# Cross-attention scores as one float32 matmul a head, and five experts' weights moved in SBUF and in the load queue

## The chip, the cores and the metric

The kernel runs on the eight cores of one Trainium2 chip, in one launch. Each core computes one quarter of the tokens of one of two batches; nothing is sent between cores. The time is device microseconds of the slowest core, from launch to end. Lower is better.

## The reference

One layer of a perceiver: cross attention from 128 tokens to a context of 2048, self attention among the 128 tokens with a causal mask, and a mixture of eight experts (two a token) plus a shared one. Everything is float32.

```python
x = x + xattn(layernorm(x), ctx)     # 16 heads of 32; q = xn @ wq.T + bq, k, v from ctx
                                     # softmax(q k / sqrt(32), masked) v, then @ wo.T + bo
x = x + attn(layernorm(x))           # causal, 16 heads of 32, its own wq, wk, wv, wo
xt = layernorm(x)
c = top2(softmax(xt @ gate_w.T))
for e in range(8):                   # D = 512, hidden 512
    y += c[:, e] * ((silu(xt @ w1[e] + b1[e]) * (xt @ w3[e] + b3[e])) @ w2[e] + b2[e])
y += (silu(xt @ sw1 + sb1) * (xt @ sw3 + sb3)) @ sw2 + sb2
x = x + y
```

## The kernel before

The program is written engine by engine: each engine's block holds its instructions in the order in which they run, and semaphores (`wait_ge`, `then_inc`) join the engines. There is no scheduler; what stands in the block is the order.

**Start.** SyncE (`sp`) and ScalarE (`act`) each issue transfers into a queue of their own. The context comes in four chunks of 512 columns. To multiply in float32r with enough precision, the context, `wk` and `wv` are each split into a high part (a cast, ScalarE or VectorE) and a low part (a subtraction), and a product is three float32r matmuls (`three_products`, L532). `first_keys` (L555) makes the keys of chunk 0 in the four banks of `S`. Queries come from `project_queries` (`plain`, L538, float32).

**Cross attention.** A group `g` is one chunk and four heads, sixteen groups in all. On TensorE a group is: `scores(g)` (L614), `times_v(g - 1)` (L640), a tile of the next chunk's values and one of its keys (L532), and the transposes of four heads' probabilities (L624). Keys and queries are held as a high and a low part, and the scores of a group are twelve float32r matmuls: three products of four heads. A head has 32 rows, so the four heads stand on four row tiles of 32 by 128 and write four banks. VectorE adds the mask and takes the minimum (`lowest`, L1184; the queries are negated), ScalarE takes the exponential (L1014), both in the ring `prob` of `PR = 8` slots, so two groups deep. The transposed probabilities go to `pt`, `PG = 2` groups deep. In groups 12 to 14 (`AHEAD`) the next group's scores stand between the second and the third transposes.

**Experts.** After the self attention come four pairs of experts (`up`, L862; `down`, L898) and the shared expert, number 8 (`last_up`, L878; `last_down`, L909). An up load is two transfers of 1024 KB, a down load one. Nine experts share seven slots: experts 7 and 8 go to the slots of 0 and 1. Slots lie in SBUF over buffers of earlier stages: an `ExitStack` that is closed gives its space to the next tensors, so a slot can be loaded only when the earlier stage is done with that space, and SyncE waits for that before it issues the load. All expert loads are in SyncE's one queue, in the order of its block.

Of the kernel before, what the change touches and what calls it, by code (L numbers as in the profile page):

```python
# [5 lines left out]
F32 = mybir.dt.float32  # L6
# [32 lines left out]
PR = 8  # L39
PG = 2  # L40
# [55 lines left out]
def perceiver_kernel(nc, x, ctxT, mask, xwT, awT, rows, own_row, smalls,  # L96
# [3 lines left out]
    with ctx:  # L100
# [75 lines left out]
        swv = sb("swv", [P, IC, D])  # L176
# [8 lines left out]
        w_up2 = sb("w_up2", [P, 2, IC, D])  # L185
# [8 lines left out]
        swo = sb("swo", [P, IC, D])  # L194
        w_down2 = sb("w_down2", [P, IC, D])
# [11 lines left out]
        k_hi = sb("k_hi", [P, IC, CK], F32R, keys)  # L207
        k_lo = sb("k_lo", [P, IC, CK], F32R, keys)
        masked = sb("masked", [P, S2], F32, keys)
        keys.close()  # L210
        w_slot4 = sb("w_slot4", [P, 3, IC, D])
# [11 lines left out]
        q_hi = sb("q_hi", [P, IC, T], F32R, att)  # L223
        q_lo = sb("q_lo", [P, IC, T], F32R, att)
# [3 lines left out]
        wq_a = prob[:, 0:4, :]  # L228
        x_a = prob[:, 4:5, :]
        xn_a = prob[:, 5:6, :]  # L230
        xnT_a = prob[:, 6, :].rearrange("p (c t) -> p c t", c=IC)
        q_raw = prob[:, 7, :].rearrange("p (c t) -> p c t", c=IC)
# [36 lines left out]
        w_up = [w_slot0[:, 0:2], w_slot1[:, 0:2], w_up2, w_up3, w_slot4[:, 0:2], w_slot5[:, 0:2], w_up6]  # L269
        w_down = [w_slot0[:, 2], w_slot1[:, 2], w_down2, w_down3, w_slot4[:, 2], w_slot5[:, 2], w_down6]  # L270
# [19 lines left out]
        q_hi_made, q_made = sem("q_hi_made"), sem("q_made")  # L290


        k0_mm, k_hi_out, k0_out = sem("k0_mm"), sem("k_hi_out"), sem("k0_out")
# [29 lines left out]
        w2_in = [sem(f"w2_in{n}") for n in range(SLOTS)]  # L323
# [22 lines left out]
        def home(g, h):  # L346
            return prob[:, (g * HPC + h) % PR, :]

# [16 lines left out]
        def _(sp):  # L365
# [4 lines left out]
            def load_down(e):  # L370
                sp.dma_start(w_down[e % SLOTS][:, :, :], w2[e]).then_inc(w2_in[e % SLOTS], 16)
# [7 lines left out]
            for ic in (1, 3):  # L379
                sp.dma_start(wv_raw[:, ic], xwT[2][:, ic]).then_inc(wv_in[ic], 16)  # L380
            sp.dma_start(small[:, :], smalls).then_inc(small_in, 16)
            sp.dma_start(wq_a[:, 0:2], xwT[0][:, 0:2]).then_inc(wq_in, 16)
# [9 lines left out]
            load_expert(1)  # L392

# [23 lines left out]
            load_expert(4)  # L417
# [3 lines left out]
            load_up(5)  # L421
# [10 lines left out]
            load_down(6)  # L432

# [93 lines left out]
        def _(pe):  # L527
# [65 lines left out]
            def project_queries():  # L593
                pe.wait_ge(wq_in, 32)
                wait_out(pe, ("X",))
                for oc in range(IC):
                    mm = plain(shared(("Q",))[:, oc * P:(oc + 1) * P],
                               lambda ic: wq_a[:, ic, oc * P:(oc + 1) * P], lambda ic: xnT_a[:, ic, :])
                mm.then_inc(ring_mm, 1)


            def scores(g):
                c, j = divmod(g, IC)
                if g == 0:
                    pe.wait_ge(q_made, 1)
                    pe.wait_ge(k0_out, IC)
# [12 lines left out]
            def transposes(g, h):  # L619
# [3 lines left out]
                for t in range(KTC):  # L623
                    mm = nc.tensor.transpose(shared(use)[:, t * P:(t + 1) * P], home(g, h)[:, t * P:(t + 1) * P], ident[:, :])  # L624
# [3 lines left out]
            def times_v(g):  # L628
# [8 lines left out]
                for t in range(KTC):  # L637
                    for h in range(HPC):
                        rows, head = slice(h * HD, (h + 1) * HD), j * HPC + h
                        mm = nc.tensor.matmul(O[rows, j * T:(j + 1) * T], v[:, c % 2, t, head * HD:(head + 1) * HD],  # L640
                                              pt[:, g % PG, h, t, :], start=(t == 0), stop=(t == KTC - 1))
# [251 lines left out]
            def down(e):  # L893

                pe.wait_ge(w2_in[e % SLOTS], 16 * (e // SLOTS + 1))
                pe.wait_ge(gT_out, e // 2 + 1)
                for j in range(FC):
                    mm = nc.tensor.matmul(O[j * OWN:(j + 1) * OWN, :], gT[:, e // 2 % 2, j, e % 2, :],  # L898
                                          w_down[e % SLOTS][:, j, :], start=(e == 0), stop=(e == NE - 2))
                mm.then_inc(y_mm, 1)  # L900

            def last_down():

                e = NE - 1
                pe.wait_ge(w2_in[e % SLOTS], 16 * (e // SLOTS + 1))
                pe.wait_ge(gT_out, EPAIRS + 1)
                for j in range(FC):
                    for c in range(FC):
                        nc.tensor.matmul(TP[c * OWN:(c + 1) * OWN, 2, 0:P], gT[:, EPAIRS % 2, j % 2, j // 2, :],  # L909
                                         w_down[e % SLOTS][:, j, c * P:(c + 1) * P], start=False, stop=False)  # L910
# [51 lines left out]
        def _(act):  # L962
# [11 lines left out]
            def first():  # L974
                for ic in range(IC):
                    act.dma_start(wk_raw[:, ic], xwT[1][:, ic]).then_inc(wk_in[ic], 16)  # L976
                act.dma_start(x_a, x.rearrange("b t d -> t b d")).then_inc(x_in, 16)
                act.wait_ge(consts, 2)
                nc.scalar.activation(spare[:, 0:1], epsc[:, 0:1], ACT.Sqrt)
                for ic in (0, 2):  # L980
                    act.dma_start(wv_raw[:, ic], xwT[2][:, ic]).then_inc(wv_in[ic], 16)
                for ic in range(IC):
# [5 lines left out]
                    if ic == 1:  # L988
                        act.dma_start(wq_a[:, 2:4], xwT[0][:, 2:4]).then_inc(wq_in, 16)
# [5 lines left out]
                for j in range(IC):  # L995
                    act.wait_ge(k0_mm, j + 1)
                    nc.scalar.activation(k_hi[:, j, :], S[:, j, :], ACT.Identity,
                                         bias=bias_x[:, 1, j:j + 1]).then_inc(k_hi_out, 1)
# [3 lines left out]
                wait_out(act, ("Q",))  # L1002
                nc.scalar.copy(q_hi[:, :, :], q_raw).then_inc(q_hi_made, 1)
# [6 lines left out]
            def exps(g, h):  # L1010
# [3 lines left out]
                nc.scalar.activation(home(g, h), home(g, h), ACT.Exp, bias=nmx[:, c, head:head + 1], scale=-1.0,  # L1014
                                     accum_out=den[:, c, head:head + 1]).then_inc(exp_done, 1)

            def probabilities_out(g, h):
                use = ("T", g, h)
                wait_full(act, use)
                if g >= PG:  # L1020
                    act.wait_ge(pv_mm, g - PG + 1)
                out_done(use, nc.scalar.copy(pt[:, g % PG, h].rearrange("p t q -> p (t q)"), shared(use)))  # L1022

# [87 lines left out]
        def _(dve):  # L1111
# [10 lines left out]
            def first():  # L1122
# [21 lines left out]
                for j in range(IC):  # L1144
                    dve.wait_ge(k_hi_out, j + 1)
                    nc.vector.scalar_tensor_tensor(k_lo[:, j, :], S[:, j, :], bias_x[:, 1, j:j + 1], f32(k_hi[:, j, :]),
                                                   ALU.add, ALU.subtract).then_inc(k0_out, 1)
                values_out(0, 0)
                wait_full(dve, ("Q",))
                for oc in range(IC):  # L1150
                    i = nc.vector.tensor_scalar(q_raw[:, oc, :], shared(("Q",))[:, oc * P:(oc + 1) * P],
                                                bias_x[:, 0, oc:oc + 1], -SC, ALU.add, ALU.mult)
                out_done(("Q",), i)
                dve.wait_ge(q_hi_made, 1)
                nc.vector.tensor_tensor(q_lo[:, :, :], q_raw, f32(q_hi[:, :, :]), ALU.subtract).then_inc(q_made, 1)
# [11 lines left out]
            def keys_out(c, j):  # L1167
# [3 lines left out]
                nc.vector.tensor_scalar(k_hi[:, j, :], shared(use), bias_x[:, 1, j:j + 1], None, ALU.add).then_inc(k_hi_out, 1)  # L1171
                dve.wait_ge(k_hi_out, IC * c + j + 1)
                out_done(use, nc.vector.scalar_tensor_tensor(k_lo[:, j, :], shared(use), bias_x[:, 1, j:j + 1],  # L1173
                                                             f32(k_hi[:, j, :]), ALU.add, ALU.subtract))

            def lowest(g, h):
# [5 lines left out]
                if g >= PR // HPC:  # L1182
                    wait_full(dve, ("T", g - PR // HPC, h))
# [301 lines left out]
```

## Time and profile before

| what | value |
|---|---|
| median of 3 runs | 236.24 us |
| the runs | 234.08, 258.72, 236.24 us |
| the profiled execution's own time | 234.88 us |
| its span, on the slowest core (6) | 233.1 us |
| TensorE busy | 221.1 us, 95% of the span |
| VectorE, ScalarE, GpSimd busy | 122.3, 112.4, 32.1 us |
| share of TensorE in the chain that ended last | 86%, DMA 7% |
| loaded from HBM by one core | 43.56 MB |

The span runs from the first to the last instruction of one core; the execution's own time is 1.8 us longer. Busy time of an engine says little by itself; what counts is which engine the others wait for in each stage. In the rows PE is TensorE, PEld its weight loads, DVE VectorE, ACT ScalarE, POOL GpSimd, SP SyncE; a q behind a name (SPq) is the issue of transfers. A float32 matmul leaves two records, a float32r one leaves one. PEclk is the granted clock as a share of full speed. "issue" stands where the engine waited for nothing that the profile shows.

### The profile page before, as it was taken

To read this page: it belongs to the slowest core of one execution; us is meant where nothing else is said; L and a number is where in the kernel's file an instruction comes from. 1 tells how busy PE (TensorE), PEld (TensorE's weight loads), DVE (VectorE), ACT (ScalarE), POOL (GpSimd) and SP (SyncE) were. 2 spreads that over 40 slices of the span, in tenths; PEclk is the share of its full clock that TensorE was granted. 3 is DMA by queue.
4 is the path that set the end of the run, shared out by engine and by line. 5 is a ranking of instruction groups with operands and counts; after the bars stand their busy time and mean duration, and the time that the engine had idled before them with its cause. 6 is when DMAs were issued, how large, how long until landed. Compare 5 with 4: busy or idle time off the path is not lost.

```text
span 233.1 us, 4944 instructions; the slowest of 8 cores (227.3 to 233.1 us)
## 1 busy us (share of the span) xinstructions
PE 221.1 (95%) x1944; PEld 158.1 (68%) x1944; DVE 122.3 (52%) x303; ACT 112.4 (48%) x257; POOL 32.1 (14%) x64
## 2 busy tenths in 40 slices
PE   7599999999999999999999999988899989996995
PEld 7488978787787787877778777767666855321232
DVE  0376773647536465375663755779975345322041
ACT  1446782638366363574643626568863256111020
POOL 1000072001240000408400000013660000000000
PEclk9799999999999999999999999999999999888688
DMA  4999993992000592000091000499989999999950
GB/s 92 220 299 331 340 315 118 271 304 122 0 3 0 177 283 83 3 0 0 3 284 80 1 0 3 136 283 314 342 251 302 325 333 337 335 353 332 343 211 14
DMA packets 8297, 43.95 MB, mean 189 GB/s; under 512 B 937, under 2 KB 1193, under 8 KB 3666
## 3 DMA queue, kind: packets, MB, share of 16 engines
q1 hardware_dynamic: 7122, 41.27, 55.1%
q10 hardware_dynamic: 1152, 2.36, 3.7%
q8 instruction: 16, 0.26, 0.4%
q14 instruction: 7, 0.06, 0.1%
HBM read 43.56 MB, written 0.07 MB: 187 GB/s over the span
## 4 chain that ended last, share of the span: by engine, by line
PE 86%; DMA 7%; ACTq 2%; ACT 2%; issue 1%; DVE 0%; SPq 0%; DVEq 0%
PE TP L532 35%; PE TP L624 12%; PE O L640 7%; DMA w_slot<-w 7%; PE S L614 6%; PE S L555 5%; PE S L862 4%; PE TP L538 3%; PE O L673 2%; PE O L898 2%; PE S L666 2%; ACTq L976 2%; PE TP L750 1%; PE S L878 1%; PE TP L650 1%
## 5 line engine op out<-in xcount | busy, mean ns | idle before, releaser
L1014 ACT ACTIVATE prob<-prob,nmx 128x512 f32<-128x512 f32 x64 | 45.5, 713 | 12.3 <-DVE nmx L1184 12.1
L1022 ACT COPY pt<-TP 128x512 f32<-128x512 f32 x46 | 25.6, 587 | 48.4 <-PE TP L624 48.1
L1184 DVE CUSTOM_DVE_ANT_0 prob<-S,masked 128x512 f32<-128x512 f32 x64 | 40.6, 687 | 3.7 <-PE S L614 3.7
L624 PE MATMUL TP<-ident,prob 128*128 128x128 f32 x256 | 33.3, 273 | 0.0
L624 PEld LDWEIGHTS TP<-ident,prob 128*128 128x128 f32 x256 | 29.5, 140 | 4.6 <-issue 0.9
L458 POOL TENSOR_TENSOR c_lo<-craw,c_hi 128x512 fp32r<-128x512 f32 x12 | 15.2, 1296 | 90.6 <-ACT c_hi L972 90.6
L532 PE MATMUL TP<-wv_hi,c_hi 128*128 128x512 f32 x64 | 26.6, 416 | 0.0
L532 PE MATMUL TP<-wv_lo,c_hi 128*128 128x512 f32 x64 | 25.1, 392 | 0.0
L532 PE MATMUL TP<-wv_hi,c_lo 128*128 128x512 f32 x64 | 25.1, 391 | 0.0
L1171 DVE TENSOR_SCALAR k_hi<-TP,small 128x512 fp32r<-128x512 f32 x12 | 9.0, 750 | 30.4 <-PE TP L532 30.4
L1165 DVE TENSOR_TENSOR v<-TP,v_bias 128x512 f32<-128x512 f32 x16 | 11.1, 691 | 19.2 <-PE TP L532 19.2
L532 PE MATMUL TP<-c_hi,wk_hi 128*128 128x512 f32 x48 | 20.0, 417 | 0.0
L640 PE MATMUL O<-pt,v 128*32 128x128 f32 x512 | 17.3, 275 | 2.3 <-ACT pt L1022 2.3
L532 PE MATMUL TP<-c_hi,wk_lo 128*128 128x512 f32 x48 | 18.9, 393 | 0.0
L532 PE MATMUL TP<-c_lo,wk_hi 128*128 128x512 f32 x48 | 18.8, 391 | 0.0
L640 PEld LDWEIGHTS O<-pt,v 128*32 128x32 f32 x512 | 13.1, 109 | 7.5 <-DVE k_lo L1173 4.4
L532 PEld LDWEIGHTS TP<-wv_hi,c_hi 128*128 128x128 f32 x64 | 12.0, 188 | 4.9 <-issue 2.4
L862 PE MATMUL S<-w_slot,x3T 128*32 128x512 f32 x80 | 14.2, 694 | 0.0
L532 PEld LDWEIGHTS TP<-wv_hi,c_lo 128*128 128x128 f32 x64 | 12.0, 188 | 2.8
L532 PEld LDWEIGHTS TP<-wv_lo,c_hi 128*128 128x128 f32 x64 | 12.0, 188 | 2.1
L1398 DVE TENSOR_TENSOR hid<-S,up_bias 128x512 f32<-128x512 f32 (+1 forms) x5 | 3.2, 637 | 18.2 <-PE S L862 17.3
L862 PE MATMUL S<-w_up,x3T 128*32 128x512 f32 x48 | 10.2, 723 | 2.5 <-DMA w_slot<-w 2.5
(213 smaller groups left out, 316.0 us busy)
## 6 DMA issues: line engine op xcount, KB each, us to landing
w_slot<-w SPq DMA_DIRECT2D x18, 1024.0 KB, 16.8
w_up<-w SPq DMA_DIRECT2D x6, 1024.0 KB, 15.3
craw<-ctxT SPq DMA_DIRECT2D x3, 1024.0 KB, 7.1
w_down<-w SPq DMA_DIRECT2D x3, 1024.0 KB, 13.0
up_bias<-eb SPq DMA_DIRECT2D x1, 1152.0 KB, 23.5
wk_raw<-xwT ACTq DMA_DIRECT2D x4, 256.0 KB, 10.8
craw<-ctxT SPq DMA_DIRECT2D x4, 256.0 KB, 10.2
wo_x<-xwT SPq DMA_DIRECT2D x1, 1024.0 KB, 10.3
```

The lines of the kernel that those rows point to most:

```text
L458: nc.gpsimd.tensor_tensor(c_lo[c % CS][:, ic], craw[c % CS][:, ic], f32(c_hi[c % CS][:, ic]), ALU.subtract).then_inc(c_made[c], 1)
L532: mm = nc.tensor.matmul(out_ap, l, r, start=(ic == 0 and n == 0), stop=(ic == IC - 1 and n == 2))
L555: mm = nc.tensor.matmul(S[:, j, :], w[:, ic, j * P:(j + 1) * P], c[:, ic, :], start=(ic == 0 and n == 0), stop=(ic == IC - 1 and n == 2))
L614: mm = nc.tensor.matmul(S[:, h, :], q[rows, j, :], k[rows, j, :], start=(q is q_hi and k is k_hi), stop=(q is q_lo))
L624: mm = nc.tensor.transpose(shared(use)[:, t * P:(t + 1) * P], home(g, h)[:, t * P:(t + 1) * P], ident[:, :])
L640: mm = nc.tensor.matmul(O[rows, j * T:(j + 1) * T], v[:, c % 2, t, head * HD:(head + 1) * HD], pt[:, g % PG, h, t, :], start=(t == 0), sto ...
L862: mm = nc.tensor.matmul(S[row:row + OWN, p, :], x3T[:, ic, :], w_up[(2 * p + i) % SLOTS][:, k, ic, :], start=(ic == 0), stop=(ic == IC - 1))
L1014: nc.scalar.activation(home(g, h), home(g, h), ACT.Exp, bias=nmx[:, c, head:head + 1], scale=-1.0, accum_out=den[:, c, head:head + 1]).the ...
L1022: out_done(use, nc.scalar.copy(pt[:, g % PG, h].rearrange("p t q -> p (t q)"), shared(use)))
L1165: out_done(use, nc.vector.tensor_tensor(v[:, c % 2, t, :], shared(use), v_bias[:, :], ALU.add))
L1171: nc.vector.tensor_scalar(k_hi[:, j, :], shared(use), bias_x[:, 1, j:j + 1], None, ALU.add).then_inc(k_hi_out, 1)
L1184: nc.vector.tensor_tensor_reduce(home(g, h), S[:, h, :], masked[:, c * CK:(c + 1) * CK], 1.0, HUGE, ALU.add, ALU.min, nmx[:, c, head:head ...
```

## The change

Keys and queries are no longer split. `k` and `q` are float32, and `scores` has four float32 matmuls a group, one a head on its row tile. The low parts, their instructions and their semaphores go. The keys of chunk 0 leave `S` through ScalarE (two) and VectorE (two). The rings are halved: `prob` has one group's four slots, `pt` one group. With the space freed, expert 2 gets up and down buffers that no earlier stage uses, and experts 7 and 8 get down buffers of their own (`w_down7`, `w_down8`, over `swv` and `swo`); expert 5 and the down weights of 4 lie over other stages than before. SyncE loads expert 2 right behind expert 1, the down weights of 4 and the up weights of 5 where those of expert 2 were, and the down weights of 7 and 8 after the self values and the output projection, ahead of the up weights of 7 and 8. At the start SyncE issues x, all of `wv` and all of `wq`; ScalarE issues `wk` alone.

```diff
-PR = 8
-PG = 2
...
+        w_up4 = sb("w_up4", [P, 2, IC, D])
+        w_down2 = sb("w_down2", [P, IC, D])
...
-        prob = sb("prob", [P, PR, CK], F32, probs)
-        pt = sb("pt", [P, PG, HPC, KTC, P], F32, probs)
+        prob = sb("prob", [P, HPC, CK], F32, probs)
+        pt = sb("pt", [P, HPC, KTC, P], F32, probs)
         probs.close()
-        w_slot5 = sb("w_slot5", [P, 3, IC, D])
         w_down3 = sb("w_down3", [P, IC, D])
+        w_down5 = sb("w_down5", [P, IC, D])
+        w_up2 = sb("w_up2", [P, 2, IC, D])
...
             load_expert(1)
+            load_expert(2)
...
-            load_down(2)
+            load_down(4)
...
-            load_up(2)
             load_up(3)
+            load_up(5)
...
-            load_expert(4)
+            load_up(4)
 
             sp.wait_ge(pv_mm, GROUPS)
             load_down(3)
-            load_up(5)
             load_down(5)
...
             load_down(6)
+            sp.wait_ge(sv_mm, 1)
+            load_down(7)
+            sp.wait_ge(oproj2_mm, 1)
+            load_down(8)
...
-            for e in range(SLOTS, NE):
-                sp.wait_ge(y_mm, e - SLOTS + 1)
-                load_down(e)
...
-                for q, k in ((q_hi, k_hi), (q_hi, k_lo), (q_lo, k_hi)):
-                    for h in range(HPC):
-                        rows = slice(h * HD, (h + 1) * HD)
-                        mm = nc.tensor.matmul(S[:, h, :], q[rows, j, :], k[rows, j, :],
-                                              start=(q is q_hi and k is k_hi), stop=(q is q_lo))
+                for h in range(HPC):
+                    rows = slice(h * HD, (h + 1) * HD)
+                    mm = nc.tensor.matmul(S[:, h, :], q[rows, j, :], k[rows, j, :], start=True, stop=True)
...
-                if g >= PG:
-                    act.wait_ge(pv_mm, g - PG + 1)
+                if g > 0:
+                    act.wait_ge(pv_mm, g)
...
-                nc.vector.tensor_scalar(k_hi[:, j, :], shared(use), bias_x[:, 1, j:j + 1], None, ALU.add).then_inc(k_hi_out, 1)
-                dve.wait_ge(k_hi_out, IC * c + j + 1)
-                out_done(use, nc.vector.scalar_tensor_tensor(k_lo[:, j, :], shared(use), bias_x[:, 1, j:j + 1],
-                                                             f32(k_hi[:, j, :]), ALU.add, ALU.subtract))
+                out_done(use, nc.vector.tensor_scalar(k[:, j, :], shared(use), bias_x[:, 1, j:j + 1], None, ALU.add))
...
-                if g >= PR // HPC:
-                    wait_full(dve, ("T", g - PR // HPC, h))
+                if g > 0:
+                    wait_full(dve, ("T", g - 1, h))
```

What the order of TensorE's instructions is at the first group's scores, before (values of chunk 0 stand on both sides; x4 is one a head):

```order
L532 MATMUL TP<-wv_hi,c_lo0 128x512
L614 MATMUL S<-k_hi,q_hi 128x512 x4
L614 MATMUL S<-k_lo,q_hi 128x512 x4
L614 MATMUL S<-k_hi,q_lo 128x512 x4
L532 MATMUL TP<-wv_hi,c_hi0 128x512
L532 MATMUL TP<-wv_lo,c_hi0 128x512
```

And after:

```order
L536 MATMUL TP<-wv_lo,c_hi0 128x512
L536 MATMUL TP<-wv_hi,c_lo0 128x512
L618 MATMUL S<-k,q 128x512 x4
L536 MATMUL TP<-wv_hi,c_hi0 128x512
L536 MATMUL TP<-wv_lo,c_hi0 128x512
```

Three rows of four became one row of four; what stands around them is as before, in all sixteen groups.

SyncE's queue from the keys of chunk 3 to the end of the loads, before (w13 is an up load, w2 a down load; `w_slot0` and `w_slot1` take experts 7 and 8 here):

```order
L371 DMA w_down2<-w2 128x2048
L368 DMA w_up2<-w13 128x2048 x2
L368 DMA w_up3<-w13 128x2048 x2
...
L368 DMA w_up6<-w13 128x2048 x2
L371 DMA w_down6<-w2 128x2048
L368 DMA w_slot0<-w13 128x2048 x2
L368 DMA w_slot1<-w13 128x2048 x2
L371 DMA w_slot0<-w2 128x2048
L371 DMA w_slot1<-w2 128x2048
```

And after, from the loads behind chunk 2 of the context on:

```order
L394 DMA craw0<-ctxT 128x2048
L370 DMA w_slot1<-w13 128x2048 x2
L373 DMA w_slot1<-w2 128x2048
L370 DMA w_up2<-w13 128x2048 x2
L373 DMA w_down2<-w2 128x2048
...
L373 DMA w_down4<-w2 128x2048
L370 DMA w_up3<-w13 128x2048 x2
L370 DMA w_up5<-w13 128x2048 x2
...
L373 DMA w_down6<-w2 128x2048
L373 DMA w_down7<-w2 128x2048
```

Expert 2's loads moved from behind the cross attention to a place early in it, and the down loads of 7 and 8 (the latter is the next row) from the end of the queue to ahead of the two last up loads.

ScalarE's first instructions, before:

```order
L976 DMA wk_raw<-xwT 128x512 x4
L977 DMA prob<-x 128x512
L979 ACT_TABLE_LOAD
L979 ACTIVATE spare<-epsc 128x1
L981 DMA wv_raw<-xwT 128x512 x2
L984 CAST c_hi<-craw 128x512 x2
```

And after:

```order
L979 DMA wk_raw<-xwT 128x512 x4
L981 ACT_TABLE_LOAD
L981 ACTIVATE spare<-epsc 128x1
L984 CAST c_hi<-craw 128x512 x2
L987 CAST wk_hi<-wk_raw 128x512
```

The transfers of x and `wv` that stood ahead of ScalarE's first cast are gone from its block; SyncE issues them.

## Rows read from the trace of the kernel before

**Rows 1.** Cores: span and mean granted TensorE clock.

```profile
core 0: 230.9 us, clock 0.993
...
core 6: 233.1 us, clock 0.962
core 7: 228.6 us, clock 0.977
```

**Rows 2.** Chain of core 6 by time: start us, us, what.

```profile
42.49 0.91 PE S L614 x8
...
163.57 0.90 PE S L614 x10
...
195.69 3.49 PE S L862 x31
...
199.57 16.15 DMA w_slot<-w
...
215.85 4.68 PE S L862 x24
```

**Rows 3.** Timeline of core 6, pair 3: start us, us, what.

```profile
215.85 0.68 PE L862 MATMUL S<-w_up,x3T 128*32 128x512 f32 x1 [2.46 <-DMA w_slot<-w]
...
215.87 0.72 PE L862 MATMUL S<-w_slot,x3T 128*32 128x512 f32 x1
...
216.36 0.77 PE L862 MATMUL S<-w_up,x3T 128*32 128x512 f32 x1
```

**Rows 4.** Stretches of core 6: busy us (count) by engine, clock, DMA.

```profile
31.00:147.00 116.00, 115.99 (x984) 91.16 (x984) 63.98 (x146) 60.88 (x145) 20.53 (x33) 1.00 0.31 98
...
168.00:196.00 28.00, 27.37 (x295) 18.83 (x297) 14.67 (x52) 14.02 (x37) 4.66 (x8) 1.00 0.96 309
196.00:216.00 20.00, 17.54 (x149) 5.19 (x145) 5.91 (x19) 4.23 (x8) 0.00 (x0) 0.86 1.00 340
216.00:233.00 17.00, 14.74 (x146) 5.40 (x141) 3.32 (x6) 1.95 (x5) 0.00 (x0) 0.75 0.52 186
```

**Rows 5.** Timeline of core 6, the start.

```profile
8.46 0.62 ACT L984 CAST c_hi<-craw 128x512 fp32r<-128x512 f32 x1 [1.82 <-issue]
...
9.13 2.07 PE L555 MATMUL S<-c_hi,wk_hi 128*128 128x512 f32 x4 [2.67 <-ACT c_hi L984]
...
10.55 0.62 ACT L984 CAST c_hi<-craw 128x512 fp32r<-128x512 f32 x1 [1.47 <-DMA craw<-ctxT]
...
10.79 0.34 ACTq L989 DMA_DIRECT2D prob<-xwT  x1
...
24.68 3.73 PE L538 MATMUL TP<-prob 128*128 128x128 f32 x32
...
31.07 0.19 PEld L614 LDWEIGHTS S<-k_hi,q_hi 32*128 32x128 f32 x4 [0.35 <-DVE q_lo L1155]
```

**Rows 6.** Timeline of core 6, second group of scores.

```profile
42.42 0.51 PE L614 MATMUL S<-k_hi,q_hi 32*128 32x512 f32 x4
42.76 0.41 PE L614 MATMUL S<-k_lo,q_hi 32*128 32x512 f32 x4
42.99 0.41 PE L614 MATMUL S<-k_hi,q_lo 32*128 32x512 f32 x4
43.33 1.08 PE L640 MATMUL O<-pt,v 128*32 128x128 f32 x32
```

**Rows 7.** Transfers: count, KB each, median us to landing.

```profile
prob<-xwT ACTq DMA_DIRECT2D x1, 512.0 KB, 13.0
```

**Rows 8.** Timeline of core 6, SyncE in the experts.

```profile
205.00 1.38 SPq L371 DMA_DIRECT2D w_slot<-w  x2
```

**Rows 9.** Chain of core 7 by time, pair 3.

```profile
212.93 3.15 PE S L862 x24
```

**Rows 10.** Waits of core 0: us in total, times, longest.

```profile
PE S L878 <- DMA w_slot<-w: 2.5, 1, 2.5
...
PE S L862 <- DMA w_slot<-w: 1.8, 1, 1.8
```

More of the change, by code:

```diff
@@ L175, in perceiver_kernel @@
         w_down6 = sb("w_down6", [P, IC, D])
-        swv = sb("swv", [P, IC, D])
+        down7 = ExitStack()
+        swv = sb("swv", [P, IC, D], F32, down7)
+        down7.close()
+        w_down7 = sb("w_down7", [P, IC, D])
         raw = ExitStack()
@@ L193, in perceiver_kernel @@
         proj.close()
-        swo = sb("swo", [P, IC, D])
-        w_down2 = sb("w_down2", [P, IC, D])
+        down8 = ExitStack()
+        swo = sb("swo", [P, IC, D], F32, down8)
+        down8.close()
+        w_down8 = sb("w_down8", [P, IC, D])
+        w_down4 = sb("w_down4", [P, IC, D])
         raw = ExitStack()
@@ L322, in perceiver_kernel @@
         w13_in = [sem(f"w13_in{n}") for n in range(SLOTS)]
-        w2_in = [sem(f"w2_in{n}") for n in range(SLOTS)]
+        w2_in = [sem(f"w2_in{e}") for e in range(NE)]
         h_mm, h_out, silu_made, g_made, gT_mm, gT_out, y_mm, y_out = (
@@ L378, in _ @@
                 sp.dma_start(craw[0][:, ic], ctxT[0, 0][:, ic]).then_inc(c0_in[ic], 16)
-            for ic in (1, 3):
+            sp.dma_start(x_a, x.rearrange("b t d -> t b d")).then_inc(x_in, 16)
+            for ic in range(IC):
                 sp.dma_start(wv_raw[:, ic], xwT[2][:, ic]).then_inc(wv_in[ic], 16)
             sp.dma_start(small[:, :], smalls).then_inc(small_in, 16)
-            sp.dma_start(wq_a[:, 0:2], xwT[0][:, 0:2]).then_inc(wq_in, 16)
+            sp.dma_start(wq_a, xwT[0]).then_inc(wq_in, 16)
             sp.dma_start(v_bias[:, :], rows[1]).then_inc(v_bias_in, 16)
@@ L640, in times_v @@
                         mm = nc.tensor.matmul(O[rows, j * T:(j + 1) * T], v[:, c % 2, t, head * HD:(head + 1) * HD],
-                                              pt[:, g % PG, h, t, :], start=(t == 0), stop=(t == KTC - 1))
+                                              pt[:, h, t, :], start=(t == 0), stop=(t == KTC - 1))
                 mm.then_inc(pv_mm, 1)
@@ L898, in down @@
                     mm = nc.tensor.matmul(O[j * OWN:(j + 1) * OWN, :], gT[:, e // 2 % 2, j, e % 2, :],
-                                          w_down[e % SLOTS][:, j, :], start=(e == 0), stop=(e == NE - 2))
+                                          w_down[e][:, j, :], start=(e == 0), stop=(e == NE - 2))
                 mm.then_inc(y_mm, 1)
@@ L909, in last_down @@
                         nc.tensor.matmul(TP[c * OWN:(c + 1) * OWN, 2, 0:P], gT[:, EPAIRS % 2, j % 2, j // 2, :],
[L910 removed]
+                                         w_down[e][:, j, c * P:(c + 1) * P], start=False, stop=False)
                 pe.wait_ge(y_copied, 1)
@@ L994, in first @@
                 act.wait_ge(small_in, 16)
-                for j in range(IC):
+                for j in (0, 2):
                     act.wait_ge(k0_mm, j + 1)
-                    nc.scalar.activation(k_hi[:, j, :], S[:, j, :], ACT.Identity,
-                                         bias=bias_x[:, 1, j:j + 1]).then_inc(k_hi_out, 1)
+                    nc.scalar.activation(k[:, j, :], S[:, j, :], ACT.Identity,
+                                         bias=bias_x[:, 1, j:j + 1]).then_inc(k0_out_act, 1)
                 act.wait_ge(mask_in, 16)
@@ L1143, in first @@
                 dve.wait_ge(small_in, 16)
[L1144 to L1147, printed above, removed]
+                for j in (1, 3):
+                    dve.wait_ge(k0_mm, j + 1)
+                    nc.vector.tensor_scalar(k[:, j, :], S[:, j, :], bias_x[:, 1, j:j + 1], None,
+                                            ALU.add).then_inc(k0_out_dve, 1)
                 values_out(0, 0)
```

67 lines of the change are left out of this document (27 added, 40 removed).

## The prediction

> **What bounds the kernel now.** I read the list of cores first [rows 1]: the profiled core is core 6, 233.1 us, whereas core 0 at 230.9 us has a higher granted clock. Then the chain of work that ended last, in order of time [rows 2]. From about 9 us to 199 us it is TensorE almost without a break: it returns sixteen times to the group of score matmuls L614, 0.91 us at the second group and 0.90 us at the last. So in the cross attention every microsecond of TensorE counts, and what VectorE, ScalarE and GpSimd do beside it does not. At 199.57 us the chain leaves TensorE: 16.15 us of a weight transfer, then 4.68 us of up-projections. That transfer is the up weights of expert 7 (counted from 0, two experts a pair), requested when the up-projection of pair 0 has freed their slot. TensorE is not idle for 16 us meanwhile; it works through pairs 1 and 2. What it loses is in the timeline [rows 3]: 2.46 us idle before pair 3, ended by the transfer. The stretches [rows 4] show why the transfer is late: the DMA engines are 96% to 100% busy from 168 us to 216 us, at 309 to 340 GB/s. One load of 1024 KB (1.05 MB) therefore costs about 3.2 us in that queue. The tail is bound by transfers that were queued late, though by a small margin. At the start, the timeline [rows 5] shows ScalarE issuing transfers before its first cast, TensorE waiting 2.67 us for that cast, and the first scores waiting for the query split.
>
> **The scores.** Before, a group has three rounds of four matmuls, each round four heads on four row tiles at once. The rounds start at 42.42, 42.76 and 42.99, and the next instruction starts at 43.33 [rows 6]: a middle round takes 0.23 us, and the first and last have 0.11 us more where the tile shape changes. Sum 0.91 us, of which 0.22 is the two borders. After, there is one round of four float32 matmuls. No row shows a float32 matmul on row tiles. The nearest rows in type and size are the expert's up-projections, float32, 512 columns, four column tiles: a float32 matmul leaves two records, and in [rows 3] four matmuls, of two experts in turn, start between 215.85 and 215.87, and the first of the second records about 0.5 us later (at a lowered clock, [rows 4]). So four tiles run together there, too. At full clock sixteen of them take 3.49 us [rows 2], 0.87 us for a round of four. The nearest rows in tile shape are the float32r scores themselves, and there the four row tiles also run together. I take 0.87 + 0.22 = 1.09 us less some rounding, that is 0.17 us more a group, and 16 x 0.17 = **+2.7 us**, all of it on TensorE's path. From below: without the borders 0.87 against 0.91, 16 x -0.04 = -0.6 us. From above, if each of the four heads ran alone: see the first rival.
>
> The Trainium skill speaks against this edit: "FP8 and Floating Point Precision", section TensorE Precision Notes, says that true FP32 takes four passes through the array. With the float32r round of the row as one pass, four passes are 4 x 0.23 = 0.92 us, and the sum would be 16 x (0.92 + 0.22 - 0.91) = +3.7 us instead of +2.7. The rows of the up-projections agree in kind: 0.87 us is 3.8 rounds of 0.23.
>
> **What goes with the split.** VectorE loses twelve instructions that made the low part of the keys, and the query and first-key splits shrink. None of these stands on the chain in the sixteen groups, so I put them at 0 there; the cover is TensorE's own row of work. Only at the start is one of them waited for: the first scores' weight load waits 0.35 us for the low part of the queries [rows 5]. That goes, since the queries' eviction now ends before the second value tile does.
>
> **The halved rings.** The minimum of head h in group g now waits until the same head's transposes of group g-1 are done, and the copies of transposed probabilities wait for the previous group's product with the values. Both are earlier than what the waiting instruction needs anyway: on TensorE the product of group g-1 stands ahead of the transposes of group g, and the scores of group g stand behind all transposes of g-1. The exception is groups 12 to 14, where the next group's scores go between the second and third transposes; there VectorE takes the copy of head 2 before heads 1 to 3, so head 3's transposes, next in TensorE's queue, are done by then. Behind such a wait the minima, exponentials and transposes would queue. I cost it at 0, with +1 us as the bound if each of the three groups lost about 0.3 us.
>
> **The start.** ScalarE no longer issues x, half of the value weights and half of the query weights. In [rows 5] its first cast starts at 8.46 after 1.82 us of which the profile shows no wait; TensorE starts its keys at 9.13. Once ScalarE is free the cast is bound by its transfers alone, and the second cast (10.55, at the end of a wait for the transfer) is not moved. What limits the gain is further on: the query projection starts at 24.68, and the second half of the query weights was issued at 10.79 and takes 13.0 us [rows 5, 7], so it lands at 23.8. The bytes requested ahead of that landing are the same after the change (keys' and values' inputs and weights, x, query weights), so TensorE can gain 0.9 us before the query projection and 0.35 us behind it: **-1.3 us**. The bounds: -2.2 if the weights land sooner on one queue; +1 if SyncE, which now issues eleven transfers up to the query weights in place of eight, brings them later.
>
> **The experts' weights.** Expert 2's three loads (3 x 1024 KB) leave the late queue for the stretch behind 38 us; the down weights of expert 4 take the place of those of expert 2. The down weights of experts 7 and 8 get buffers of their own and are requested ahead of the two last up weights; before, they were issued at 205.00 behind them [rows 8]. So ahead of expert 7's up weights there are three loads less and two more: one load, 3.2 us sooner. On core 6 they would arrive at about 215.7 - 3.2 = 212.5, while TensorE is ready at 215.85 - 2.46 = 213.4. The wait goes, 2.5 us. With it goes the lowered clock behind it: the next 24 records take 4.68 us on core 6 [rows 2] and 3.15 us on core 7 [rows 9], which entered that pair without a wait, so 1.5 us more. Tail: **-4.0 us**, with TensorE itself the next limit, and 0.9 us of margin. On core 0 the waits are 1.8 and 2.5 us [rows 10]; 3.2 us of their 4.3 go. The bounds for the tail: -2.5 to -4.7. The extra loads behind 38 us go to a stretch with 98 GB/s on average [rows 4], behind the context chunk in the same queue, and nothing waits for them.
>
> **Sum.** +2.7 - 1.3 - 4.0 = -2.6 us. The profiled execution took 234.88 us, so 232.3 us. The runs shown have a median of 236.24 and a fastest of 234.08; the profiled one lies between them, and I keep it as the base.
>
> **Rivals.**
> 1. *The row tiles do not overlap in float32.* The two records of one head share a row tile. If they must start in order, head after head, a head overlaps the next by one record only: five steps of 0.43 us (half of 0.87), 2.15 us and the borders, 2.37 us a group, 1.46 more, 16 x 1.46 = +23.4; time 234.9 + 23.4 - 5.3 = 253 us, slower. It decides the sign once a group takes more than 1.25 us. For it: no row shows float32 on row tiles. Against it: [rows 3], where the second records do not come between those of other tiles. Chance 0.08. The Trainium skill, "TensorE: Matmul & The Clock Gate", Part 3, says that matmuls keep strict program order in start and end; taken literally for the two records this is the rival, and the column-tile rows do not bear that out.
> 2. *The tail gives little.* The weights come sooner but TensorE's own work in the tail is longer: cores 6 and 7 have a granted clock below full there, 0.86 on core 6 from 196 to 216 us and 0.75 behind it [rows 4], and core 7 ended at 228.6 us [rows 1] with its pairs back to back. If the slowest core is one that had no wait, only +2.7 - 1.3 remain, or less if the start gains nothing: 235 to 238, say 236 us. Chance 0.17.
> 3. *All of it goes well.* The round costs 0.90 us, the start gives 2 us, the tail 4.5 and the clock stays up: 234.9 - 0 - 2 - 4.5 = 228.4 us. Chance 0.13.
>
> The forecast itself has 0.62. A measurement of this kernel tells about 2% from no change, 4.7 us here. Forecast and rival 2 lie within it, save 0.08 of the forecast's spread on the fast side and 0.02 of rival 2's on the slow one. Faster 0.21, same 0.69, slower 0.10. For the range I leave out rival 1 and the outermost part of rivals 2 and 3: from the sum with the cheap scores (-0.6 - 1.3 - 4.0 = -5.9) at 229.0 to rival 2's 236.5.
>
> **What would show it.** A score group from its first start to the next instruction: 1.05 to 1.1 us right, under 0.95 or over 1.3 wrong. The query projection should start near 23.8 on a core that starts like core 6, ended by its weights, and no wait for a query split should stand before the first scores. In the tail TensorE's wait for the experts' weights should be under 1 us on every core, the DMA engines free before 218 us, and the chain all TensorE behind 196 us. The prediction is wrong if the sixteen score groups change the middle stretch by more than 4 us, if TensorE waits for minima or copies in groups 12 to 15, or if the start is later.

## The result and the profile after

The changed kernel takes 232.27 us (median of four runs, 231.95 to 232.74), the kernel before 234.08 to 236.24 beside it; the ratio is 0.9868, 95% interval 0.9819 to 0.9918, so about 3.1 us less (1.9 to 4.3). That is 1.3%, inside the 2% within which the prediction counted a time as the same. Medians and ranges here are of the undisturbed runs alone, and so are the ratios. The profiled execution took 232.45 us, with 230.7 us on its slowest core, core 6 again.

The cores, as in [rows 1] (span, mean granted TensorE clock):

```profile
core 0: 230.4 us, clock 1.000
core 1: 230.0 us, clock 0.993
...
core 6: 230.7 us, clock 0.993
core 7: 225.6 us, clock 1.000
```

The chain of core 6 by time, as in [rows 2], is TensorE from 20.83 us to the end. A score group is 1.07 us (0.91 and 0.90 before), expert pair 3 takes 2.58 us where its first piece took 4.68, and no transfer stands in the tail. At the front stands one, of the context:

```profile
2.11 14.12 DMA craw<-ctxT
20.83 4.35 PE S L559 x12
...
34.23 1.07 PE S L618 x8
...
169.06 1.07 PE S L618 x8
...
201.37 6.04 PE S L865 x55
...
217.02 2.58 PE S L865 x24
```

The timeline of core 6 at a score group, as in [rows 6]: one round from 45.63 to the next instruction at 46.70.

```profile
45.63 1.14 PE L618 MATMUL S<-k,q 32*128 32x512 f32 x8
46.70 1.07 PE L643 MATMUL O<-pt,v 128*32 128x128 f32 x30
```

Its timeline at pair 3, as in [rows 3]: no idle time ahead of the first record, which starts when the down-projections before it end.

```profile
215.10 1.92 PE L901 MATMUL O<-w_down,gT 128*32 128x512 f32 x16
216.84 0.59 PE L865 MATMUL S<-w_up,x3T 128*32 128x512 f32 x1
216.85 0.59 PE L865 MATMUL S<-w_slot,x3T 128*32 128x512 f32 x1
```

The stretches of core 6, cut as in [rows 4] (busy us and count for TensorE, its weight loads, VectorE, ScalarE, GpSimd; granted clock, DMA share, GB/s). In the tail the clock is 1.00 and 0.99 where it was 0.86 and 0.75, and in the last stretch the DMA engines are 0.22 busy in place of 0.52. The middle stretch, to which expert 2's weights have moved, has 131 GB/s in place of 98, at no visible cost.

```profile
31.00:147.00 116.00, 116.00 (x925) 87.31 (x924) 55.54 (x136) 60.83 (x145) 20.64 (x33) 1.00 0.37 131
...
196.00:216.00 20.00, 19.91 (x220) 8.31 (x224) 7.26 (x27) 6.56 (x14) 0.00 (x0) 1.00 1.00 341
216.00:233.00 17.00, 12.31 (x158) 4.91 (x150) 4.07 (x7) 2.19 (x6) 0.00 (x0) 0.99 0.22 91
```

SyncE on core 6, as in [rows 8]: the three last down weights go ahead of the up weights of experts 7 and 8.

```profile
189.92 7.62 SPq L373 DMA_DIRECT2D w_down<-w  x3
204.87 2.56 SPq L370 DMA_DIRECT2D w_slot<-w  x4
```

Two cores do not fit. Core 1 waited in the tail, for expert 8's up weights (waits, as in [rows 10]; cores 4 and 5 waited 0.8 and 0.7 us, the other five not at all):

```profile
PE S L881 <- DMA w_slot<-w: 2.3, 1, 2.3
```

And core 6 started late. Its timeline, as in [rows 5], has the first cast 1.0 us sooner (7.48 against 8.46) and the keys 0.7 us sooner (8.46 against 9.13), but then the projection of the queries at 27.76, 3.1 us later than before (24.68). The second block has SyncE's issue of the query weights, at 13.51; before, ScalarE issued their second half at 10.79.

```profile
7.48 0.62 ACT L984 CAST c_hi<-craw 128x512 fp32r<-128x512 f32 x1 [1.20 <-DMA craw<-ctxT]
...
8.46 1.17 PE L559 MATMUL S<-c_hi,wk_hi 128*128 128x512 f32 x4 [1.13 <-DVE wk_hi L1120]
...
20.17 0.66 PE L592 MATMUL TP<-ident,prob 128*128 128x128 f32 x4 [2.00 <-DVE prob L1115]
20.58 1.95 PE L559 MATMUL S<-c_hi,wk_hi 128*128 128x512 f32 x4
...
27.76 3.73 PE L542 MATMUL TP<-prob,pt 128*128 128x128 f32 x32
```

```profile
13.51 0.64 SPq L385 DMA_DIRECT2D pt<-xwT  x1
```

In place of one wait of 2.67 us TensorE waits piece by piece, the last time 2.00 us for the normalised x; behind that four matmuls take 1.95 us where four took 1.17, and the row of the stretch 20 to 23 us has the granted clock at 0.62, that is for most of it at the lower level of 1.2 GHz:

```profile
20.00:23.00 3.00, 2.83 (x10) 2.35 (x11) 2.24 (x5) 1.50 (x3) 0.00 (x0) 0.62 0.92 262
```

By core 6 alone the sum would read: start +3.1 us (first scores at 34.2 against 31.1), first to last score start +2.3 (135.3 against 133.0), and from the first up-projection to the end of the span 29.5 us in place of 37.6, -8.1; together -2.7 (spans 233.1 and 230.7: -2.4, the rest lies between the stretches). Over all eight cores it reads otherwise: the mean of the first score starts goes from 31.0 to 31.6 us, the middle by +2.3 on each core, and the mean tail from 34.3 to 30.3 us, -4.0. Which of the two is the change, and which is the one profiled execution, the experiments had to tell.

One more row of the kernel before bears on this: core 7, which waited for no weights, in the stretches of [rows 4].

```profile
196.00:216.00 20.00, 20.00 (x165) 5.78 (x157) 5.85 (x18) 3.91 (x6) 0.00 (x0) 0.86 1.01 343
216.00:233.00 17.00, 10.29 (x126) 4.40 (x122) 3.32 (x6) 1.95 (x5) 0.00 (x0) 0.81 0.38 133
```

Its granted clock fell as core 6's did, to 0.86 and 0.81, and from its first up-projection to the end it took 33.5 us; core 6 of the changed kernel, with no wait and the clock at 0.99 to 1.00, took 29.5. So 4.0 us of core 7's time went with the lowered clock alone.

### The profile page after: what moved, and what is told of

It reads as the page before. It is cut to its first block, busy times and chain, and to the rows that moved or that the text cites. A ratio compares the mean times of both kernels' runs of the same rounds, so it can differ in the third digit from the quotient of the medians.

```text
span 230.7 us, 4805 instructions; the slowest of 8 cores (225.6 to 230.7 us)
## 1 busy us (share of the span) xinstructions
PE 219.9 (95%) x1880; PEld 155.0 (67%) x1880; DVE 111.1 (48%) x288; ACT 110.4 (48%) x254; POOL 32.0 (14%) x64
## 4 chain that ended last, share of the span: by engine, by line
PE 89%; DMA 6%; DVE 2%; ACT 1%; issue 1%; SPq 1%; DVEq 0%
PE TP L536 36%; PE TP L627 12%; PE S L618 7%; PE O L643 7%; PE S L865 6%; DMA craw<-ctxT 6%; PE O L901 3%; PE TP L542 3%; PE O L676 2%; PE S L559 2%; PE S L669 2%; PE TP L753 1%; PE TP L653 1%; PE TP L892 1%; ACT pt L1018 1%; PE S L881 1%
## 5 line engine op out<-in xcount | busy, mean ns | idle before, releaser
L1018 ACT COPY pt<-TP 128x512 f32<-128x512 f32 x46 | 25.5, 586 | 48.6 <-PE TP L627 48.2
L627 PEld LDWEIGHTS TP<-ident,prob 128*128 128x128 f32 x256 | 29.5, 140 | 5.7 <-issue 1.7
L1165 DVE TENSOR_SCALAR k<-TP,small 128x512 f32<-128x512 f32 x12 | 9.0, 751 | 30.5 <-PE TP L536 30.5
L618 PE MATMUL S<-k,q 32*128 32x512 f32 x128 | 18.2, 640 | 0.0
L1183 DVE COPY pt<-TP 128x512 f32<-128x512 f32 x18 | 12.3, 681 | 0.0
L1010 ACT ACTIVATION_READ_ACCUMULATOR prob<-prob,nmx 128x1 f32 x64 | 11.9, 186 | 0.0
```

What stands on the lines that cost most here:

```text
L1010: nc.scalar.activation(home(h), home(h), ACT.Exp, bias=nmx[:, c, head:head + 1], scale=-1.0, accum_out=den[:, c, head:head + 1]).then_inc( ...
L1018: out_done(use, nc.scalar.copy(pt[:, h].rearrange("p t q -> p (t q)"), shared(use)))
L1165: out_done(use, nc.vector.tensor_scalar(k[:, j, :], shared(use), bias_x[:, 1, j:j + 1], None, ALU.add))
L1183: out_done(use, nc.vector.tensor_copy(pt[:, h].rearrange("p t q -> p (t q)"), shared(use)))
```

## The experiments

Eleven runs followed, ten of edited kernels and one of the changed kernel again. "Tail" is from the first up-projection to the end of the span, "middle" from the start of the first score record to the start of the last. Ratios are to the kernel before, run in the same set. The questions: does the start cost or give; is it the loads' place in the queue that gave the tail; what is in a score group.

**Start undone.** The changed kernel with the first transfers issued as before.

```diff
-  (SyncE) x; wv 0..3; small; wq whole
+  (SyncE) wv 1, 3; small; wq first half
+  (ScalarE) x; wv 0, 2; after the second key cast: wq second half
```

> The changed kernel with the first transfers issued as before: ScalarE again issues x, value-weight rows 0 and 2 and the second half of the query weights; all else as changed. Theory A (the start got later because SyncE, with every first transfer in its own block, issues the query weights at 13.5 us in place of 8.4 and 10.8): first scores 1 to 2.5 us sooner on the slow cores than in the changed kernel, time 230 to 231.5 us. Theory B (the late start of the changed profile is only the spread of the first transfers from run to run): first scores on the mean of the cores within 0.5 us of the changed kernel, time 232 to 232.7 us.

Measured: 233.56 us (231.82 to 234.07), ratio 0.9897 (0.9813 to 0.9981). This is above both ranges expected. Undoing it did not bring the 3.1 us back: the time is, if anything, longer, by 0.7 us by the ratios. First scores of the cores at 28.7 to 34.8 us, mean 31.8; tail 29.8 on the mean, with waits for weights of 0.2 to 0.7 us on three cores. So a start as late as core 6's comes with the old order, too.

**Scores alone.** The kernel before with unsplit keys and queries, nothing else.

```diff
-  for q, k in ((q_hi, k_hi), (q_hi, k_lo), (q_lo, k_hi)): 4 matmuls
+  4 matmuls of q, k in float32
```

> The kernel before with one part of the change alone: unsplit keys and queries and four float32 matmuls a group; rings, start and loads as before. Theory A (a group's scores cost 0.17 us more, all on TensorE's path, 16 x 0.17 = 2.6 us, less 0.35 us for the query split at the start): time 2 to 2.6 us over the kernel before, ratio 1.009 to 1.011, middle stretch 2.6 us longer. Theory B (the middle's loss is made up elsewhere, because the later end of the attention leaves the late loads more time before they are waited for): the tail's wait shrinks by what the middle loses and the time is within 0.7 us of the kernel before.

Measured: 238.19 us (237.37 to 239.16), ratio 1.0120 (1.0038 to 1.0203): +2.8 us. The middle is 135.2 to 135.4 us on every core, and the tail waits for the experts' weights as before the change (1.0 to 3.4 us on one expert pair or expert, on every core).

**Loads back.** The changed kernel with the five experts' weights requested as before.

```diff
-  expert 2 after expert 1; down 7 and 8 ahead of up 7 and 8
+  up 2 and down 2 late; down 7 and 8 behind, in freed slots
```

> The changed kernel with SyncE's expert loads queued and released as before (expert 2 behind the cross attention, down weights of 7 and 8 last, behind their waits); buffers, scores and start as changed. Theory A (the earlier loads are what shortens the tail): TensorE's waits for weights in the tail come back, 2 to 4.5 us by core, and the time is 3 to 5 us over the changed kernel, 235 to 237 us. Theory B (the tail is shorter because TensorE's clock did not fall to 0.81 on cores 6 and 7, which was chance): time within 1.5 us of the changed kernel, clocks near 1.00 on all cores.

Measured: 236.39 us (235.43 to 237.13), ratio 1.0039 (1.0002 to 1.0077), 4.1 us above the changed kernel. Tail 33.5 us on the mean, and the wait that the change was to remove is there again. The granted clocks of the cores are 0.985 to 1.000, so it is not a lowered clock as on cores 6 and 7 before. Core 1:

```profile
PE S L864 <- DMA w_slot<-w: 3.0, 1, 3.0
```

**Split scores with early loads.** The halved rings free 16 KB a partition even with split keys and queries, so this is the kernel before with the halved rings, expert 2's up weights early and down 7 and 8 ahead of up 7: two loads less ahead of up 7, two more.

> The kernel before (split keys and queries, twelve float32r matmuls, ScalarE issuing as before) with rings halved, and with the loads moved as far as the space allows: expert 2's up weights behind expert 1, its down weights with the up weights of 4, down weights of 7 and 8 in buffers of their own ahead of the last up weights. Theory A (scores +2.6, loads -4, start no gain): the loads' gain without the scores' cost, 1 load of 1024 KB later than in the changed kernel, time 228.5 to 230.5 us. Theory B (the halved rings cost with float32r scores, or the clock decides the tail): 231.5 to 233 us.

Measured: 236.49 us (233.29 to 236.77), ratio 1.0011 (0.9945 to 1.0078). Both expectations missed. The middle is 133.0 to 133.6 us with rings of half the length, so the rings cost nothing; but the tail kept its waits, the longest on core 7:

```profile
PE S L872 <- DMA w_slot<-w: 3.8, 1, 3.8
```

I had counted the loads moved early and not those put in front. Net none is moved ahead of expert 7's up weights, and nothing is gained; in the changed kernel it is one (three less, two more).

**Down weights behind.** The last kernel with down 7 and 8 requested behind up 7 and 8: now up 7 has two loads less ahead of it.

```diff
-  load_down(7); load_down(8); then load_up(7); load_up(8)
+  load_up(7); load_up(8); then load_down(7); load_down(8)
```

> The split-score kernel with halved rings of the run before (expert 2's up weights requested early, 236.8 us), with one change: the down weights of experts 7 and 8 are requested behind the up weights of experts 7 and 8 instead of ahead of them, still in buffers of their own. Theory A (a load's place in the one late queue, about 3.2 us a place, sets the tail; ahead of expert 7's up weights there are now two loads less than in the kernel before): the waits for expert 7's up weights go from 1.3 to 3.8 us to under 0.5, the tail from the first up-projection to the end of the span is 29 to 31 us on every core, and the time is that of the changed kernel less the dearer scores, 232.3 - 2.7 = 229.6; I expect 229 to 231 us. Theory B (the changed kernel gained because the last down weights no longer wait for buffers that the down-projections free): the down weights are late instead, and the time stays at 236 to 237 us.

Measured: 231.95 us (230.64 to 233.05), ratio 0.9843 (0.9766 to 0.9920): 4.5 us less than the same kernel with the down weights ahead (4.0 by the ratios), and 1 us above the range expected. No core waits for expert 7; for expert 8 three wait 1.1 to 1.9 us and a fourth 0.5. The stretches of core 1 point at the reason: the queue runs dry, 0.74 busy from 200 to 208 us.

```profile
200.00:208.00 8.00, 8.00 (x77) 2.79 (x73) 3.68 (x15) 2.69 (x6) 0.00 (x0) 1.00 0.74 269
```

The up weights of experts 7 and 8 cannot be requested before the slots of experts 0 and 1 are free. SyncE's timeline on core 1:

```profile
202.98 3.25 SPq L376 DMA_DIRECT2D w_slot<-w  x4
```

**The same order in the changed kernel.**

> The changed kernel with one edit: the down weights of experts 7 and 8 behind the up weights of experts 7 and 8 in the queue. Theory A: expert 7's up weights come three loads sooner than before the change in place of one; TensorE is the limit of the tail already, so at most core 1's 2.3 us wait goes, and the time stays at 231.5 to 232.5 us. Theory B (the gain needs the last down weights early): waits of 1 us and more for them, 233.5 to 236 us.

Measured: 232.72 and 232.75 us, ratio 0.9880 (0.9796 to 0.9963), waits for experts' weights of 0.2 to 0.5 us on two cores and none on the others, tail 29.7 on the mean: the same time as the changed kernel. With one load sooner TensorE was already the limit there; two more give nothing.

**Start alone.** The kernel before with the changed kernel's issue order at the start.

> The kernel before with the change at the start alone: SyncE issues x, all value weights and the query weights in one piece, ScalarE only the key weights; scores split, rings whole, experts' weights as before. Theory A (as predicted, -1.3 us): 234.4 to 235.3 us, first scores near 30 us on the mean of the cores (31.0 before). Theory B (the later issue of the query weights eats the earlier first cast; the differences of single cores in the profiles are chance): 235.6 to 236.6 us. Theory C (the +3.1 us of the slowest core in the profiles are the change's doing): 237 to 239 us and first scores at 32 us or later on the mean.

Measured: 233.52 us (233.22 to 233.80), ratio 0.9913 (0.9854 to 0.9973): -2.0 us, below every range expected. The first scores start at 30.9 us on the mean of the cores, 31.0 before, so the profile shows less of it than the times. On core 5 TensorE waited for nothing from 5 to 35 us and the first scores started at 27.6; on core 4, with three waits, at 34.0. The wait that the prediction names is on core 6:

```profile
PE TP L539 <- DMA prob<-xwT: 1.3, 1, 1.3
```

**Both put together.** The kernel with the down weights behind, and this start.

> The split-score kernel with the down weights behind (as in the first run of this set) and the changed kernel's start. If the terms add up: 229.6 us plus what the start alone gives, so 228.3 us by the predicted -1.3, 229.6 by nothing, 231 to 232 if the start costs 1 to 3 us. Tail 29 to 31 us on every core in each case, score groups 0.9 us.

Measured: 231.20 us (230.79 to 231.75), ratio 0.9826 (0.9742 to 0.9910); 0.4 us less, by the ratios, than without the new start, and 2.9 us above the sum by the predicted -1.3, 1.6 above the sum with nothing for the start; that sum had 229.6 for the kernel that measured 231.95. This start does not fill the queue at 200 us, and that was still missing.

**Expert 7 into free buffers.** To keep the queue from running dry, expert 7's up weights go where the self-attention's value and output weights were, which are free before pair 0 has run; the last down weights go into expert 0's slot.

```diff
+  after the self values: load_up(7), one half; after their output projection: the other
   wait for pair 0
-  load_up(7); load_up(8); load_down(7); load_down(8)   # 7 and 8 down in own buffers
+  load_up(8); load_down(7); load_down(8)               # into the slot of expert 0
```

> Split scores, halved rings, the changed kernel's start, expert 2's up weights early as in the run with the down weights behind; new: expert 7's up weights go to the two buffers that the self-attention's value and output weights leave (requested at about 188 and 195 us, before the up-projection of pair 0 has freed a slot at about 203), and the down weights of experts 7 and 8 go behind everything into the freed slot of expert 0. Theory A (with the down weights behind, the queue ran dry: 0.72 to 0.76 busy from 200 to 208 us on core 1, because the last up weights cannot be issued before their slot is free, and this is why waits of 1.1 to 1.9 us for expert 8 were left): the DMA engines stay busy, no wait of TensorE for the experts' weights over 0.5 us, tail 29 to 30.5 us on every core, 229.5 to 231 us. Theory B (a dry queue costs nothing, what is left is the start): as with the down weights behind and the same start, 231 to 232 us.

Measured: 230.11 us (229.69 to 230.83), ratio 0.9776 (0.9728 to 0.9824), beside 232.04 for the unedited changed kernel in the same set. Tail 29.4 to 29.5 us on all eight cores, none waits for weights, and the queue stays full from 200 to 216 us on seven of them, core 5 for one (on core 1 it is 0.74 busy from 208 us on, without a wait):

```profile
200.00:208.00 8.00, 8.00 (x77) 2.66 (x71) 3.49 (x14) 2.31 (x4) 0.00 (x0) 1.00 0.99 343
208.00:216.00 8.00, 8.00 (x84) 2.40 (x80) 1.92 (x3) 1.00 (x2) 0.00 (x0) 1.00 1.00 346
```

It is the fastest of all: split scores, halved rings, the new start and the new order of loads.

**Scores twice.**

```diff
+  for _ in range(2):
       4 matmuls of q, k in float32
```

> The changed kernel with the four float32 score matmuls of each group issued twice, the second time into the same banks. A group then has two rounds and the same two borders of tile shape. Theory A (a round of four is 0.87 us as the up-projections have it, and the two borders are the other 0.2): a group goes from 1.07 to 1.94 us, the stretch from the first to the last score start from 135.3 to 149 us, 246 us in all. Theory B (four passes of the split round's 0.23): 1.99 us, and about 1 us more in all. Theory C (the tiles overlap only in part, a round is 1.07 us and borders cost nothing): 2.14 us, 152.5 us for the stretch, 249.5 us in all.

Measured: 246.09 us, middle 149.0 to 149.1 us on every core. The timeline of core 0:

```profile
46.40 2.00 PE L619 MATMUL S<-k,q 32*128 32x512 f32 x16
48.33 1.08 PE L644 MATMUL O<-pt,v 128*32 128x128 f32 x32
```

A group of two rounds is 1.93 us, so one round is 1.93 - 1.07 = 0.86 us and the two borders are 0.21 us.

**The changed kernel again.**

> The changed kernel once more, unedited, beside the others of this set. Theory A (the +3.1 us at the start of the slowest core in the first profile was that core's chance; over eight cores the start gives 0.4 to 1.3 us): mean of the first score starts of the eight cores 30.9 to 31.6 us, 231.9 to 232.8 us in all. Theory B (the start of the changed kernel is later): mean over 32 us.

Measured: 232.04 us (231.06 to 232.16), ratio 0.9834 (0.9763 to 0.9905). First scores at 29.0 to 33.8 us, mean 31.3; tail 29.7 on the mean. Core 1 waited 1.0 us in the tail, the others not. Core 6 starts its scores at 29.0 this time: the 34.2 of the first profile does not belong to the change.

## Why the prediction was right, and where it missed

The time and its sign came as forecast, 232.3 predicted and 232.27 measured. That they agree so closely is luck: the change itself is known to 1.9 to 4.3 us. Step by step:

- **Scores, +2.7.** Right in size and working. The sum took 0.87 us for the round from the up-projections and 0.22 for the borders; the doubled scores give 0.86 and 0.21. The middle, which holds fifteen of the sixteen groups, is 2.3 us longer on each core, about 2.5 for sixteen. Alone the edit costs +2.8 us (0.9 to 4.8). The rival that the heads go one after another (2.37 us a group) is out: four row tiles share the 0.86 us. The figure of the Trainium skill ("FP8 and Floating Point Precision", TensorE Precision Notes), four passes for true float32, is nearly what the runs show: 0.86 us is 3.7 of the split rounds' 0.23.
- **Tail, -4.0.** Right on the mean of the eight cores, -4.0 us, and by undoing the loads alone (4.1 us by the medians). The step from which it follows, one load sooner in a queue that is always full, is shown from both sides: net no load sooner gave nothing, one gave it, more gave no more in the changed kernel. But the working from core 6 missed: there it was -8.1. The step that failed is the reference for "the lowered clock behind it", 1.5 us: it was taken against core 7, whose clock was lowered itself (0.81 in pair 3). The difference of the two cores' tails, 37.6 - 33.5 = 4.1, is the wait of 2.5 and these 1.5; the other 4.0 core 7 lost as well, without a wait, to the lowered clock from 200 us on. Rival 2 had named that clock, but not that it could be gone in the next execution. So the mean of -4.0 holds about 1.0 of it (two cores of eight); the waits, summed over the cores, went from 24.4 to 3.8 us, which is 2.6 on the mean. The value free of it is that of the loads undone: tails of 33.5 us on the mean against 30.3 and 29.7 in the two profiles of the changed kernel, 3.2 and 3.8, none of them with such a clock. "Under 1 us on every core" missed too, by core 1's 2.3 us, and on core 6 the transfers ended at about 219 us, not before 218.
- **Start, -1.3.** The mark of it missed: the query projection of core 6 came at 27.76 and not near 23.8. By the prediction's own sign ("if the start is later") this profile spoke against it: the first scores are later on core 6 and on the mean (31.6 against 31.0). Of the time, four pairs of kernels that differ in the start (the last also in the rings) give, by their ratios to the kernel before, -0.7 (the changed kernel against its start undone), -2.0 (start alone), -0.4 (with the down weights behind) and -1.9 (loads back against scores alone). Their mean is about -1.2, near the forecast, but only one of the four has an interval of its own that excludes zero, so the sign is likely and the size is not known. The step that failed is "it lands at 23.8", the same after the change because the same bytes are ahead: on core 6 the query weights were issued at 13.51, 2.7 us later, and landed at 26.2. "TensorE can gain 0.9 us before the query projection" then cannot hold on that core. On the mean it nearly does: over five profiles with the old start and seven with the new one TensorE's keys start at 9.2 and 7.7 us, the query weights land at 23.7 and 24.1, and the query projection starts at 25.5 and 24.8. Over the same profiles with the old start the first scores are at 31.0 to 33.1 us on the mean of the cores, 31.9 together; with the new one at 30.9 to 31.6, together 31.3. Within one profile the cores differ by 4 to 7 us. On core 6 of the changed kernel it was a string of waits for transfers and what is made from them, with DMA engines 0.87 to 1.04 busy in each 3 us from 8 to 35 us, and a stretch at the lower clock behind the last of these waits. The wait for the query weights that the prediction named, 0.2 to 1.8 us, shows on one to five cores of each profile with the new start.
- **Rings and split, 0.** Right: TensorE's middle is unchanged with halved rings, and in groups 12 to 15 it waits for no minimum. Its waits for copied probabilities on core 6 are 0.7 to 0.8 us each, as before, so the sign "if TensorE waits for copies" could not tell a cost.

So the score term held in size and working; the tail and start terms held on the mean of cores and kernels, not on the core from which they were worked out. On core 6 their misses, +4.4 and -4.1, cancelled.

What stays open is why some cores start 4 to 7 us later than others in the same execution with the same program, and why the clock of cores 6 and 7 of the first profile fell. The mean clock of the core that has the lowest, averaged over the runs, is 0.969 to 0.975 before (by set), 0.993 after, 0.992 in the fastest kernel, 0.981 with the start alone and 0.985 with everything but the start. The profiles show two kinds of fall. One stands behind a long wait of TensorE and is short: core 1 after its 2.3 us wait (0.58 from 220 to 224 us), and with the loads put back cores 1, 5 and 7 after waits of 3.0, 2.4 and 2.8 us (0.65 to 0.73 from 216 to 220 us); but core 0 of the kernel before kept 1.00 through two waits [rows 10], and core 3 with the loads put back through one of 2.8 us. The other lasts from about 200 us to the end and takes two neighbouring cores at once, cores 6 and 7 before and cores 0 and 1 with the start alone; it began with TensorE busy without a break and needs no wait, as core 7 shows. Its cause I did not test, nor whether the change prevents it.

## What to carry to other kernels

Where weights stream through one full queue, count for each load how many net loads stand ahead of it, those newly put in front included, and look when its own buffer comes free: with nothing else left to request until then, the queue runs dry. Take a term on an eight-core kernel from the mean over the cores and check it with a second profile, since the slowest core of one execution mixes chance with change. Before a core is taken as the undisturbed one, read its clock. To size an unknown matmul, issue it twice: the difference is the round, the rest is the change of tile shape.

## What the runs showed of the hardware

Four float32 matmuls on four 32-row tiles, 512 columns each, take 0.86 us together, as four on 32-column tiles do (3.49 us for sixteen [rows 2]). Going to this tile shape and back costs 0.21 us in float32 (1.07 - 0.86) and 0.22 in float32r (0.91 - 3 x 0.23). A split into three float32r rounds (0.91 us with the borders) is faster than one float32 round (1.07). The granted clock of two neighbouring cores can fall in the same execution to 0.81 on the mean, between its two levels of 1.2 and 2.4 GHz, with TensorE busy without a break before (4.00 of the 4 us from 196 to 200 us on cores 6 and 7 before); the tail of the one that waited for no weights took 33.5 us in place of 29.5.
